# Layer norm statistics on ScalarE instead of the vector engine, for three of four token groups

## The chip, the cores and the metric

The kernel runs on one core of a Trainium2 chip. The core has a matmul engine (TensorE, called PE in the profile, with its weight loads as PEld), a vector engine (VectorE, DVE), a scalar engine (ScalarE, ACT), GpSimd (POOL) and SyncE (SP), which here only issues transfers. Each engine runs its own list of instructions in order; semaphores tie the lists together. The metric is the device time of one execution in microseconds.

## The reference

x has 32 batches of 64 tokens with 512 features. Two residual layers follow one another; the change concerns the layer norm at the head of the first. Cut to what matters:

```python
def _layernorm(x, axis=-1, eps=1e-05):
    m = jnp.mean(x, axis=axis, keepdims=True)
    v = jnp.var(x, axis=axis, keepdims=True)
    return (x - m) / jnp.sqrt(v + eps)
...
# attention: 32 query heads, 8 key/value heads of 128, rotary q and k, 64 tokens a batch
q = (query @ Wq); k = (key @ Wk); v = (value @ Wv)
logits = MAX_ATTN_VAL * jnp.tanh(einsum(q, k) * ATTN_MULT / MAX_ATTN_VAL)
weights = softmax(where(mask, logits, -1e30))
attn @ Wo
...
x = x + xattn(_layernorm(x), ctx, ctx, mask, Wq, Wk, Wv, Wo)
x = x + ffn(_layernorm(x), ...)
```

Only q depends on the normalised x; k and v come from the context.

## The kernel before, in words

The 2048 tokens are 16 tiles of 128, in four groups of 512 (NG = 4, TPG = 4 tiles a group). x stays in SBUF as x_res for the whole kernel. Each float32 operand of a large matmul is split into a high and a low half in float16, and three products of halves are summed in PSUM.

There are 32 bodies, one for each pair of key/value head and group. Body n finishes the attention of pair n (scores, tanh, exponentials, mask, sums, probabilities, values) and computes q, k and v of pair n+1. Group 0 and group 1 are normalised and transposed in the start, ahead of body 0; group 2 is normalised in body 0 (`ln=2`) and group 3 in body 1 (`ln=3`), as `walk` says. From body 2 on there is no layer norm of this kind until the feed-forward part, which has its own statistics.

The order on each engine is written out by hand. The layer norm of a group passes through these steps:

- DVE, `statistics(g)`: wait for x, four `bn_stats` (L1251) and four `bn_aggr` (L1258) into mv. In the start it stands between `v_low(0)` and the rotation of q head 0 (`rotate_q`, L1276 to L1284); in bodies 0 and 1 at the head of the body.
- GpSimd, `inverse_root(g)`: variance plus epsilon, negated mean, power -0.5, and their product, into rstd and shift_n (L1106 to L1111). Behind it in GpSimd's list stand `q_low` (the low half of q, L1122), `rotated_q` (the sum of a rotation, L1127) and the low half of the context (L1117).
- ACT, `normalise(g, tiles)`: xn = x * rstd + shift_n (L817). In the start two tiles go before `q_high(0, 1)` and two after it; in the bodies all four go after `q_high(m, 0)`.
- PE, `transpose_x(g)` (L462), tile by tile, or for group 3 `transpose_last_x` (L475), which waits for all four tiles; the transposes land in PSUM.
- ACT, `xt_high` (L807), then DVE, `xt_low` (L1271), make the halves of xT, from which q is projected (L374).

The waits that tie DVE to the rest: `rotate_q(m, h)` waits for the q matmuls and for `q_low` two heads earlier; `k_low(0)` waits for `k_high(0)` on ACT, which waits for the sum on GpSimd. PE does `score(n, f)` only when all `q_low` of the pair are done, and starts the q matmuls of body 0 when DVE has read the k of pair 1. In body 0 PE fills its waits with `keep_warm` matmuls whose result nobody reads, and then waits for `xt_low(ln)` before `values(n, 0)`.

Of the kernel before, what the change touches and what calls it, by code (L numbers as in the profile page):

```python
# [8 lines left out]
ALU = mybir.AluOpType  # L9
ACT = mybir.ActivationFunctionType  # L10
AX_X = mybir.AxisListType.X

P = 128
# [7 lines left out]
TPG = GROUP // P  # L21
# [57 lines left out]
def xattn_ffn_kernel(nc, x, ctx_t, mask_t, weights, consts, ffn_w, out):  # L79
    with ExitStack() as stack:  # L80
        def sb(name, shape, dt=F32):
            return stack.enter_context(nc.sbuf_tensor(name, shape, dt))

        def sem(name):
            return stack.enter_context(nc.semaphore(name))
# [36 lines left out]
        mneg = sb("mneg", [P, TPG])  # L122
        shift_n = sb("shift_n", [P, TPG])
        pow_e = sb("pow_e", [P, TPG])
        ident = consts_sb[:, C_ID:C_ID + P]
        ones = consts_sb[:, C_ONES:C_ONES + P]

# [54 lines left out]
        mask_f, mask_n, mask_ok = sem("mask_f"), sem("mask_n"), sem("mask_ok")  # L182
        ln_v, ln_pow, ln_x, ln_xd = sem("ln_v"), sem("ln_pow"), sem("ln_x"), sem("ln_xd")
        ln_arg, ln_shift = sem("ln_arg"), sem("ln_shift")
        xt_ps, xt_hi, xt_lo = sem("xt_ps"), sem("xt_hi"), sem("xt_lo")
        q_ps, k_ps, v_ps = sem("q_ps"), sem("k_ps"), sem("v_ps")
        q_read, k_read = sem("q_read"), sem("k_read")
# [600 lines left out]
        def _(act):  # L788
# [3 lines left out]
            def ctx_high(g, at=0, n=PART, half=0):  # L792

                act.wait_ge(c_in[g], 16 * (half + 1 if g == NG - 1 else 1))
                if g == 2:
                    act.wait_ge(c0_even, KC // 2)
                    act.wait_ge(c0_odd, KC // 2)
                elif g == NG - 1:
                    act.wait_ge(ctx_split, 2)
                nc.scalar.copy(cT[:, 2 * PART * g + at:2 * PART * g + at + n],  # L800
                               ctx_raw[g][:, at:at + n] if g < NG - 1 else c_raw[:, :]).then_inc(ctx_hi, 1)
# [8 lines left out]
            def normalise(g, tiles):  # L810

                act.wait_ge(ln_shift, g + 1)
                wait(act, xt_ps, KC * g)
                for p in tiles:
                    if g == 0:
                        act.wait_ge(x0_in[p], 16)
                    nc.scalar.activation(xn[:, p, :], x_res[:, TPG * g + p, :], ACT.Identity,  # L817
                                         bias=shift_n[:, p:p + 1], scale=rstd[:, p:p + 1]).then_inc(ln_x, 1)

            def q_high(m, h):  # L820
                act.wait_ge(*q_rotated(m, h))
                wait(act, scores, 2 * m)
                nc.scalar.copy(qT[:, 0, h, :], rot_c[:, h % 2, :]).then_inc(q_hi, 1)  # L823
# [54 lines left out]
            xt_high(0)  # L878
            v_high(0)
            ctx_high(1, 0, PART // 2)  # L880
            ctx_high(1, PART // 2, PART // 2, 1)
            q_high(0, 0)
            normalise(1, (0, 1))
            q_high(0, 1)
            normalise(1, (2, 3))
            k_high(0)
            xt_high(1, (0, 1))
            q_high(0, 2)
# [60 lines left out]
            def body(n, ln=None):  # L949
# [2 lines left out]
                capped_exponentials(n)  # L952
                if ln == 2:
                    split_first_hi(4)
                if ln == NG - 1:
                    ctx_high(2)
                if n in TWO_CHUNKS:
                    split_chunk_hi(late_chunk(n) - 1)
                if n == 2:
# [136 lines left out]
        def _(pool):  # L1096
            nc.gpsimd.memset(pow_e[:, :], -0.5).then_inc(ln_pow, 1)
            pool.wait_ge(ln_pow, 1)

            def inverse_root(g):  # L1100
                pool.wait_ge(ln_v, 2 * TPG * (g + 1))
                if g > 0:
                    pool.wait_ge(*normalised(g - 1, TPG - 1))
                if g == 1:
                    pool.wait_ge(*normalised(0, 1))
                nc.gpsimd.tensor_scalar(veps[:, :], mv[:, :, 1], LN_EPS, None, ALU.add).then_inc(ln_arg, 1)  # L1106
                nc.gpsimd.tensor_scalar(mneg[:, :], mv[:, :, 0], -1.0, None, ALU.mult).then_inc(ln_arg, 1)
                pool.wait_ge(ln_arg, 2 * g + 2)
                nc.gpsimd.tensor_tensor(rstd[:, :], veps[:, :], pow_e[:, :], ALU.pow).then_inc(ln_pow, 1)
                pool.wait_ge(ln_pow, g + 2)  # L1110
                nc.gpsimd.tensor_tensor(shift_n[:, :], mneg[:, :], rstd[:, :], ALU.mult).then_inc(ln_shift, 1)  # L1111
# [39 lines left out]
            pool.wait_ge(mask_ok, 4)  # L1151
            nc.gpsimd.tensor_scalar(mask01[:, :], mask01[:, :], 1.0, None, ALU.add).then_inc(mask_ok, 1)
            ctx_low(1, 0, PART // 2)
            ctx_low(1, PART // 2, PART // 2, 1)
            inverse_root(1)
            q_low(0, 0)
            rotated_q(0, 1)
            rotate_sum(k_rot_pair(0), k_read, 1).then_inc(k_rot_pool, 1)
# [30 lines left out]
            def body(n, ln=None):  # L1189
                m = n + 1  # L1190
                mask_keys(n)
                if ln is not None:
                    inverse_root(ln)
                if n == 2:
                    ctx_low(NG - 1, PART // 2, PART // 2, 1)
                first = carries(n, FFN_FIRST)
# [43 lines left out]
        def _(dve):  # L1240
# [12 lines left out]
            def variance(g):  # L1253
                base = 2 * TPG * g
                wait(dve, ln_shift, g)
                for p in range(TPG):
                    dve.wait_ge(ln_v, base + p + 1)
                    nc.vector.bn_aggr(mv[:, p, :], bn[:, p, :]).then_inc(ln_v, 1)  # L1258

            def statistics(g):  # L1260
                dve.wait_ge(x_in[g], 16)
                for p in range(TPG):
                    tile_statistics(g, p)
                variance(g)

            def xt_low(g, chunks=range(KC)):
                banks = xt_banks if g < NG - 1 else (*pv_ps, *pv_ps)
# [98 lines left out]
            split_first_lo(3)  # L1366
            xt_low(0)
            v_low(0)
            statistics(1)
            dve.wait_ge(mask_ok, 5)  # L1370
            rotate_q(0, 0)
            rotate_q(0, 1)
# [108 lines left out]
            def body(n, ln=None):  # L1481
# [3 lines left out]
                if first is not None:  # L1485
                    open_statistics(first, range(TPG))
                    open_variance(first)
                if ln is not None:
                    statistics(ln)
                if n == 0:  # L1490
                    k_low(1)
                for h in range(QPK):
# [217 lines left out]
```

## Time and profile before

| | us |
|---|---|
| median of 3 runs | 1114.1 (1112.87 to 1114.65) |
| the profiled execution | 1115.54 |
| its span, first to last instruction | 1113.7 |
| PE busy | 1070.3 (96%) |
| DVE busy | 875.7 (79%) |
| ACT busy | 386.7 (35%) |
| GpSimd busy | 461.6 (41%) |

Times in the rows are counted from the start of the span. A busy share is a mean over the whole span; what happens in one stage is read from the timeline of that stretch. The granted clock is a share of PE's full clock: 1.00 is 2.4 GHz and 0.50 is 1.2 GHz.

### The profile page before, as it was taken

What the parts mean: (1) busy time and instruction counts of PE and PEld (TensorE: products, weight loads), DVE (VectorE), ACT (ScalarE), POOL (GpSimd) and SP (SyncE); (2) the same over time, 40 slices, a digit from 0 to 9 for tenths busy, and PEclk for the clock granted to TensorE, in tenths of its full rate; (3) what the DMA queues carried; (4) which work ended last, traced back from release to release, by engine and by line L of the source; (5) the groups of instructions that cost most, each with busy time, mean ns of one, the idle gap of its engine ahead of it and who ended that gap; (6) DMA issues with size and microseconds to landing.
All of it is one profiled execution on the core that took longest, in us unless ns stands there. A gap on an engine that the chain in (4) does not pass through costs nothing.

```text
span 1113.7 us, 18610 instructions
## 1 busy us (share of the span) xinstructions
PE 1070.3 (96%) x7512; PEld 564.7 (51%) x7512; DVE 875.7 (79%) x1298; ACT 386.7 (35%) x665; POOL 461.6 (41%) x377
## 2 busy tenths in 40 slices
PE   8988999999999999999999999999999999999886
PEld 6554555455555555555544555555454454454443
DVE  6978887877788878878777778788768767768587
ACT  4555322233333333333232333333323323332324
POOL 4664444443433344443444333344434333433415
PEclk9989999999999999999999999999999999999998
DMA  9101201111111211111111111111200000000004
GB/s 371 48 18 55 67 23 41 44 44 44 44 42 36 67 34 44 44 43 31 33 44 44 44 44 43 35 44 63 79 20 21 20 1 20 20 2 20 20 1 151
DMA packets 45860, 53.13 MB, mean 48 GB/s; under 512 B 3792, under 2 KB 37200, under 8 KB 45136
## 3 DMA queue, kind: packets, MB, share of 16 engines
q1 hardware_dynamic: 44336, 49.65, 13.6%
q10 hardware_dynamic: 1440, 2.30, 0.6%
q8 instruction: 59, 0.97, 0.4%
q14 instruction: 25, 0.20, 0.1%
HBM read 47.48 MB, written 4.46 MB: 47 GB/s over the span
## 4 chain that ended last, share of the span: by engine, by line
PE 75%; DVE 17%; ACT 2%; issue 2%; POOL 2%; DMA 1%; ACTq 0%; DVEq 0%; SPq 0%
PE proj_ps L374 37%; PE out_ps L374 25%; PE pv_ps L445 4%; DVE rot_s L1279 4%; PE score_ps L423 3%; PE score_ps L431 2%; DVE rot_c L1276 2%; DVE rot_c L1284 2%; PE pv_ps L374 1%; DVE attn L1245 1%; DVE xn L1410 1%; DVE rden_c L1318 1%; DMA m_u<-mask_t_dram 1%; DVE bn L1394 1%; DVE x_res L1338 1%
## 5 line engine op out<-in xcount | busy, mean ns | idle before, releaser
L374 PE MATMUL out_ps<-w,attn 128*128 128x512 f16 x1536 | 352.7, 380 | 0.2 <-DVE w L1245 0.2
L374 PE MATMUL proj_ps<-xT,w 128*128 128x512 f16 x1524 | 350.6, 380 | 2.0 <-DVE rden L1279 1.1
L374 PEld LDWEIGHTS out_ps<-w,attn 128*128 128x128 f16 x1536 | 150.0, 98 | 183.0 <-issue 5.1
L374 PEld LDWEIGHTS proj_ps<-xT,w 128*128 128x128 f16 x1524 | 141.8, 98 | 178.4 <-issue 19.9
L1122 POOL TENSOR_TENSOR qT<-rot_c,qT 128x512 f16<-128x512 f32 x128 | 149.0, 1164 | 154.9 <-ACT qT L823 154.9
L1276 DVE TENSOR_TENSOR rot_c<-proj_ps,cos_q 128x512 f32<-128x512 f32 x128 | 87.7, 685 | 148.0 <-PE proj_ps L374 147.8
L1168 POOL TENSOR_TENSOR e<-e,mask 128x512 f32<-128x512 f32 x64 | 80.8, 1284 | 238.0 <-ACT e L947 238.0
L1279 DVE TENSOR_TENSOR rot_s<-proj_ps,sin_q 64x512 f32<-64x512 f32 x256 | 176.1, 688 | 3.4
L839 ACT CAST prob<-e 128x512 f16<-128x512 f32 x64 | 39.5, 618 | 350.1 <-POOL e L1173 350.1
L1173 POOL TENSOR_TENSOR e<-e,rden 128x512 f32<-128x512 f32 x64 | 81.1, 1267 | 187.0 <-DMA rden<-rden_d 187.0
L1284 DVE TENSOR_TENSOR rot_c<-rot_c,rot_s 128x512 f32<-128x512 f32 x155 | 138.7, 895 | 5.4
L823 ACT CAST qT<-rot_c 128x512 f16<-128x512 f32 x128 | 78.8, 616 | 164.1 <-DVE rot_c L1284 161.7
L1245 DVE SCALAR_TENSOR_TENSOR attn<-pv_ps,attn 128x512 f16<-128x512 f32 x128 | 82.2, 684 | 26.3 <-ACT attn L845 25.1
L1338 DVE SCALAR_TENSOR_TENSOR x_res<-out_ps,x_res 128x512 f32<-128x512 f32 x128 | 87.4, 683 | 12.4 <-PE out_ps L374 12.1
L374 PE MATMUL proj_ps<-w,cT 128*128 128x128 f16 x1536 | 93.2, 221 | 0.0
L374 PEld LDWEIGHTS proj_ps<-w,cT 128*128 128x128 f16 x1536 | 87.9, 99 | 6.8 <-issue 6.7
L1177 POOL TENSOR_TENSOR prob<-e,prob 128x512 f16<-128x512 f32 x64 | 84.9, 1326 | 3.2 <-ACT prob L839 3.2
L374 PE MATMUL proj_ps<-cT,w 128*128 128x512 f16 x372 | 85.4, 379 | 0.0
L845 ACT ACTIVATE attn<-pv_ps 128x512 f16<-128x512 f32 x128 | 69.2, 592 | 45.2 <-PE pv_ps L445 45.2
L445 PE MATMUL pv_ps<-prob,v 64*128 64x256 f16 x768 | 54.3, 275 | 13.1 <-DVE xT L1271 6.1
L1318 DVE RECIPROCAL rden_c<-score_ps 128x128 f32<-128x128 f32 x64 | 60.6, 947 | 0.0
L374 PEld LDWEIGHTS proj_ps<-cT,w 128*128 128x128 f16 x372 | 36.2, 98 | 43.4
(210 smaller groups left out, 914.8 us busy)
## 6 DMA issues: line engine op xcount, KB each, us to landing
w_raw<-weights_dram SPq DMA_DIRECT2D x28, 640.0 KB, 3.9
rden<-rden_d SPq DMA_DIRECT2D x128, 128.0 KB, 2.9
x_res<-x_dram SPq DMA_DIRECT2D x3, 1024.0 KB, 18.0
out_dram<-x_res SPq DMA_DIRECT2D x12, 256.0 KB, 2.0
w<-weights_dram SPq DMA_DIRECT2D x2, 640.0 KB, 12.6
cT<-ctx_t_dram SPq DMA_DIRECT2D x4, 256.0 KB, 5.3
x_res<-x_dram ACTq DMA_DIRECT2D x4, 256.0 KB, 5.5
cT<-ctx_t_dram SPq DMA_DIRECT2D x1, 1024.0 KB, 13.6
```

The lines of the kernel that those rows point to most:

```text
L374: last = nc.tensor.matmul(out_ap, a, b, start=i == 0, stop=i == len(terms) - 1)
L445: last = nc.tensor.matmul(pv_ps[j][:, cols], v[rows, a, 2 * f + pp, :], prob[rows, b, f, cols], start=i == 0, stop=i == 2)
L823: nc.scalar.copy(qT[:, 0, h, :], rot_c[:, h % 2, :]).then_inc(q_hi, 1)
L1122: nc.gpsimd.tensor_tensor(qT[:, 1, h, :], rot_c[:, h % 2, :], qT[:, 0, h, :], ALU.subtract).then_inc(q_lo, 1)
L1168: nc.gpsimd.tensor_tensor(by_batch(e[:, f, :]), by_batch(e[:, f, :]), over_batches(mask01[:, :]), ALU.mult).then_inc(masked, 1)
L1173: nc.gpsimd.tensor_tensor(e[:, f, :], e[:, f, :], rden[:, f, :], ALU.mult).then_inc(probs, 1)
L1177: nc.gpsimd.tensor_tensor(prob[:, 1, f, :], e[:, f, :], prob[:, 0, f, :], ALU.subtract).then_inc(p_lo, 1)
L1245: return nc.vector.scalar_tensor_tensor(out=dst, in0=src, scalar=scale, in1=hi, op0=ALU.mult, op1=ALU.subtract)
L1276: nc.vector.tensor_tensor(by_batch(pair[0]), by_batch(bank[:, :]), over_batches(cos), ALU.mult)
L1279: last = nc.vector.tensor_tensor(by_batch(pair[1][to, :]), by_batch(bank[of, :]), over_batches(sin[of, :]), ALU.mult)
L1284: return nc.vector.tensor_tensor(pair[0], pair[0], pair[1], ALU.add)
L1338: nc.vector.scalar_tensor_tensor(out=tile, in0=out_ps[p % 2][:, :], scalar=1.0 / (A_SCALE * W_SCALE), in1=tile, op0=ALU.mult, op1=ALU.add) ...
```

## The change

For groups 1, 2 and 3 the sum of x over a row and the sum of (x - mean)^2 come from two ACT passes over each tile, whose main output goes to xn as scratch and whose accumulator goes to x_sum or x_sq. GpSimd makes the negated mean out of the sums between the two passes, and the inverse root and the shift after them. `statistics` leaves DVE for these groups; group 0 keeps its old form. In the start, all four normalising tiles of group 1 now come after `q_high(0, 1)`.

```diff
+            def row_sums_of_x(g):
+                act.wait_ge(x_in[g], 16)
+                act.wait_ge(xt_ps, KC * g)
+                for p in range(TPG):
+                    nc.scalar.activation(xn[:, p, :], x_res[:, TPG * g + p, :], ACT.Identity,
+                                         accum_out=x_sum[:, p:p + 1]).then_inc(ln_sum, 1)
+            def row_squares_of_x(g):
+                act.wait_ge(ln_mean, g)
+                for p in range(TPG):
+                    nc.scalar.activation(xn[:, p, :], x_res[:, TPG * g + p, :], ACT.Square, bias=mneg[:, p:p + 1],
+                                         accum_out=x_sq[:, p:p + 1]).then_inc(ln_sq, 1)
...
             ctx_high(1, 0, PART // 2)
+            row_sums_of_x(1)
             ctx_high(1, PART // 2, PART // 2, 1)
+            row_squares_of_x(1)
             q_high(0, 0)
-            normalise(1, (0, 1))
             q_high(0, 1)
-            normalise(1, (2, 3))
+            normalise(1, range(TPG))
             k_high(0)
...
                 if ln == 2:
                     split_first_hi(4)
+                if ln is not None:
+                    row_sums_of_x(ln)
                 if ln == NG - 1:
                     ctx_high(2)
+                if ln is not None:
+                    row_squares_of_x(ln)
...
+            def negative_mean(g):
+                pool.wait_ge(ln_sum, TPG * g)
+                nc.gpsimd.tensor_scalar(mneg[:, :], x_sum[:, :], -1.0 / HID, None, ALU.mult).then_inc(ln_mean, 1)
+            def inverse_root_of_squares(g):
+                pool.wait_ge(ln_sq, TPG * g)
+                nc.gpsimd.tensor_scalar(veps[:, :], x_sq[:, :], 1.0 / HID, LN_EPS, ALU.mult, ALU.add).then_inc(ln_arg, 1)
+                pool.wait_ge(ln_arg, g + 2)
+                nc.gpsimd.tensor_tensor(rstd[:, :], veps[:, :], pow_e[:, :], ALU.pow).then_inc(ln_pow, 1)
+                pool.wait_ge(ln_pow, g + 2)
+                nc.gpsimd.tensor_tensor(shift_n[:, :], mneg[:, :], rstd[:, :], ALU.mult).then_inc(ln_shift, 1)
...
             ctx_low(1, 0, PART // 2)
+            pool.wait_ge(ln_xd, 2)
+            negative_mean(1)
             ctx_low(1, PART // 2, PART // 2, 1)
-            inverse_root(1)
+            inverse_root_of_squares(1)
...
                 if ln is not None:
-                    inverse_root(ln)
+                    negative_mean(ln)
+                    inverse_root_of_squares(ln)
...
             v_low(0)
-            statistics(1)
             dve.wait_ge(mask_ok, 5)
...
-                if ln is not None:
-                    statistics(ln)
                 if n == 0:
                     k_low(1)
```

## Rows read from the trace of the kernel before

**Rows 1.** The page: PE, and the chain that ended last, by engine.
```profile
PE 1070.3 (96%) x7512; PEld 564.7 (51%) x7512; DVE 875.7 (79%) x1298; ACT 386.7 (35%) x665; POOL 461.6 (41%) x377
...
PE 75%; DVE 17%; ACT 2%; issue 2%; POOL 2%; DMA 1%; ACTq 0%; DVEq 0%; SPq 0%
```

**Rows 2.** Timeline, DVE: start us, busy us, line, operation, out<-in, shape, count.
```profile
21.53 2.46 DVE L1251 BATCH_NORM_STATS2 bn<-x_res 128x6 f32<-128x512 f32 x4
...
24.19 0.66 DVE L1276 TENSOR_TENSOR rot_c<-proj_ps,cos_q 128x512 f32<-128x512 f32 x1
...
36.18 1.53 DVE L1284 TENSOR_TENSOR rot_c<-rot_c,rot_s 128x512 f32<-128x512 f32 x1
...
48.10 0.69 DVE L1284 TENSOR_TENSOR rot_c<-rot_c,rot_s 128x512 f32<-128x512 f32 x1
...
59.89 1.74 DVE L1284 TENSOR_TENSOR rot_c<-rot_c,rot_s 128x512 f32<-128x512 f32 x1
61.56 1.27 DVE L1271 TENSOR_TENSOR xT<-out_ps,xT 128x512 f16<-128x512 f32 x2
```

**Rows 3.** Timeline, ACT; in brackets the idle time before it and its releaser.
```profile
27.01 0.62 ACT L823 CAST qT<-rot_c 128x512 f16<-128x512 f32 x1 [4.24 <-DVE rot_c L1284]
...
44.44 0.83 ACT L790 ACTIVATE w<-w 128x768 f16<-128x768 f32 x1
48.83 0.62 ACT L823 CAST qT<-rot_c 128x512 f16<-128x512 f32 x1 [3.56 <-DVE rot_c L1284]
49.35 2.93 ACT L817 ACTIVATE xn<-x_res,shift_n,rstd 128x512 f32<-128x512 f32 x4
...
73.33 1.93 ACT L800 CAST cT<-xT 128x2048 f16<-128x2048 f32 x1
...
78.33 2.93 ACT L817 ACTIVATE xn<-x_res,shift_n,rstd 128x512 f32<-128x512 f32 x4
```

**Rows 4.** Timeline, GpSimd (POOL).
```profile
28.43 1.16 POOL L1122 TENSOR_TENSOR qT<-rot_c,qT 128x512 f16<-128x512 f32 x1
...
47.28 0.23 POOL L1106 TENSOR_SCALAR veps<-mv 128x4 f32<-128x4 f32 x1
...
47.90 1.04 POOL L1109 TENSOR_TENSOR rstd<-veps,pow_e 128x4 f32<-128x4 f32 x1
```

**Rows 5.** Timeline, TensorE (PE).
```profile
21.82 1.03 PE L519 MATMUL proj_ps<-xT,w 128*128 128x512 f16 x4
...
42.25 2.75 PE L374 MATMUL proj_ps<-xT,w 128*128 128x512 f16 x12 [1.10 <-DVE rden L1279]
...
62.89 1.46 PE L445 MATMUL pv_ps<-prob,v 64*128 64x256 f16 x12 [3.78 <-DVE xT L1271]
64.29 4.80 PE L374 MATMUL proj_ps<-w,cT 128*128 128x128 f16 x48
...
82.05 1.04 PE L475 MATMUL pv_ps<-consts_sb,xn 128*128 128x128 f32 x8
...
99.67 0.83 PE L445 MATMUL pv_ps<-prob,v 64*128 64x256 f16 x12 [2.30 <-DVE xT L1271]
100.43 2.85 PE L374 MATMUL proj_ps<-w,cT 128*128 128x128 f16 x48
...
1078.95 5.23 PE L764 MATMUL pv_ps<-cT,xT 128*64 128x512 f32 x8 [4.53 <-DVE cT L1582]
```

**Rows 6.** Windows: busy us by engine, then PE's granted clock, DMA share, GB/s.
```profile
62.00:64.00 2.00, 1.11 (x12) 0.75 (x12) 0.83 (x2) 0.81 (x2) 1.11 (x2) 0.50 0.00 0
...
1079.00:1080.00 1.00, 1.00 (x2) 0.38 (x3) 1.00 (x3) 0.98 (x3) 0.00 (x0) 0.50 0.00 0
```

**Rows 7.** Groups of ACT by line: busy us, mean ns | idle before, releaser.
```profile
L907 ACT ACTIVATE c_raw<-c_raw 128x512 f32<-128x512 f32 x4 | 2.5, 629 | 0.1
...
L903 ACT ACTIVATE c_raw<-score_ps,xT 128x512 f32<-128x512 f32 x2 | 1.4, 690 | 16.0 <-PE score_ps L374 16.0
...
L1055 ACT ACTIVATE gate<-gate 128x12 f32<-128x12 f32 (+1 forms) x2 | 0.4, 210 | 1.7 <-DVE gate L1601 1.7
```

More of the change, by code:

```diff
@@ L124, in xattn_ffn_kernel @@
         pow_e = sb("pow_e", [P, TPG])
+        x_sum = sb("x_sum", [P, TPG])
+        x_sq = sb("x_sq", [P, TPG])
         ident = consts_sb[:, C_ID:C_ID + P]
@@ L184, in xattn_ffn_kernel @@
         ln_arg, ln_shift = sem("ln_arg"), sem("ln_shift")
+        ln_sum, ln_mean, ln_sq = sem("ln_sum"), sem("ln_mean"), sem("ln_sq")
         xt_ps, xt_hi, xt_lo = sem("xt_ps"), sem("xt_hi"), sem("xt_lo")
@@ L1098, in _ @@
             pool.wait_ge(ln_pow, 1)
+            def negative_mean(g):
[8 more added lines that the diff above has]
+                nc.gpsimd.tensor_tensor(shift_n[:, :], mneg[:, :], rstd[:, :], ALU.mult).then_inc(ln_shift, 1)
             def inverse_root(g):
                 pool.wait_ge(ln_v, 2 * TPG * (g + 1))
[L1102 to L1105, printed above, removed]
                 nc.gpsimd.tensor_scalar(veps[:, :], mv[:, :, 1], LN_EPS, None, ALU.add).then_inc(ln_arg, 1)
@@ L1258, in variance @@
                     nc.vector.bn_aggr(mv[:, p, :], bn[:, p, :]).then_inc(ln_v, 1)
[L1260 to L1264, printed above, removed]
             def xt_low(g, chunks=range(KC)):
```

## The prediction

> **What bounds the kernel now.** I read the page first: TensorE (PE) is busy 96% of the span, and the chain that ended last is 75% PE and 17% VectorE (DVE) [rows 1]. So a change off PE's path is worth nothing, and whatever holds PE up costs its full length. All three edited places lie in the first 90 us, so I read each engine's timeline there. In this stretch PE is not yet the only bound: at 42.25 and 62.89 it sits idle until DVE is done [rows 5].
>
> Group 1, the start: the statistics hold DVE from 21.53 to 24.19, where the rotation of q head 0 begins [rows 2], though its matmuls end at 21.82 + 1.03 = 22.85 [rows 5]. Group 2, body 0: the same work follows after PE has got going at 42.25, and PE waits at 62.89 for the last low half of xT, which DVE writes from 61.56 [rows 2, 5]. Group 3, body 1: its statistics hold nothing that PE waits for; PE runs through to the transposes of xn at 82.05 [rows 5], and the normalised tiles were ready, 78.33 + 2.93 = 81.26 [rows 3].
>
> **What is removed.** Three times 2.7 us of DVE. In the start DVE could use 24.19 - 22.85 = 1.3 of it (below that its q is not there); in body 0 about 1.0, for then it waits for the next q; in body 1 nothing. GpSimd keeps four small operations a group; the negated mean only moves ahead. No DMA moves, no queue of SP or POOL for transfers is passed; the wait for x passes to ScalarE, and x is there, for DVE began at 21.53 without a wait.
>
> **What is added.** Eight ScalarE (ACT) passes of 128x512 a group, three groups. The trace has no accumulating pass. The sums are nearest to the plain Square, 0.63 us; the squares, with a bias per partition, to the Identity with one, 0.69 [rows 7]. Back to back such passes start about 0.1 sooner than they end: four normalising passes of 0.80 take 2.93 [rows 3], so 0.52 and 0.60 each. Below: the accumulator costs nothing, four sums 2.2, four squares 2.55. Above: a read after each, at the price of the smallest ACT operation, 0.21 [rows 7], with a small margin and no overlap, 3.5 and 3.95. I take a read of 0.2 partly overlapped, 3.0 and 3.4, nearer the upper end because a sum has to leave the engine somehow.
>
> The Trainium skill's "VectorE: DVE Perf Modes" (Two Vector instructions with no wait between them) calls an operation of that engine that writes out its accumulator two instructions. No row here shows whether ScalarE does so; by it the upper end would be the sum, without it the lower one.
>
> Between the passes come two round trips: negated mean about 0.4 (0.23 plus handing over), then add and power, 0.23 + 1.04 [rows 4], a shift about as short as the add, and their gaps, 1.65 from the last square to the normalising. No table load is added: Square already runs late in the kernel beside Tanh and Exp.
>
> **Does ACT hide it?** ACT idles 4.24 us before q_high at 27.01 and 3.56 at 48.83 [rows 3], and less than that in body 1. Each place now gets 6.4 us of passes, and the inverse root, which before ran beside ACT's idle time, starts only after them. It does not fit in any of the three.
>
> **Start.** ACT: sums 21.75 to 24.75, second context half to 25.7, squares to 29.1. GpSimd stands at the wait for the squares, and q_low(0,0), the sum of q head 1 and that of k queue behind it. Root to 30.85, where q_low(0,0) began at 28.43 [rows 4]: +2.4. Between q_high(0,1) and k_high now stand all four normalising tiles in place of two; two are half of the 2.93 at 49.35: +1.4 [rows 3]. Against that, the sum of q head 3 on DVE no longer meets GpSimd: 1.53 [rows 2] becomes 0.7, -0.8. The rest of the chain (k_low, q head 3, xT low, k rotation, PE at 42.25) keeps its length. Start: +3.0; the 1.3 that DVE gains is lost here, since it must wait for q_low(0,0) before q head 2. Bounds from the passes: +1.35 to +4.05.
>
> **Body 0.** In times with that 3.0: split ends near 48.2 (44.44 + 0.83 + 3.0), sums to 51.2, squares 51.65 to 55.05, root to 56.8, normalising to 59.8 where it ended at 49.35 + 2.93 = 52.3 [rows 3]. PE stands from 54.7 until the first tile at 57.6. Transposes to 60.25, q head 3 to 62.85, DVE's products to 65.2, the sum, two low halves (1.2) and then PE's values. The sum takes 0.69 at 48.10 and 1.74 at 59.89 [rows 2]: PE's values start at 67.2 or 68.25 against 62.89, +4.3 or +5.35. I take +5.0 for start and body 0 together, bounds +1.7 and +7.1 (the passes count twice).
>
> Of that sum the row shows that the slow one ran beside a GpSimd multiplication; "SBUF — State Buffer" of the Trainium skill (Who interferes with whom) says that a VectorE instruction with two SBUF inputs contends with GpSimd's reads. By the rule, as GpSimd would again be multiplying there, the sum is 5.35; without it 4.3.
>
> **What comes back there.** Before the 62.89 values PE had idled 3.78 us, the granted clock fell to 0.50 [rows 6], and values and v took 1.46 + 4.80 us against 0.83 and 2.85 at 1.00 later [rows 5]: 2.6 us. In the new order the fillers after q head 3 end about 66, so the idle is only 1 to 2 us, and 2.30 us of idle at 99.67 did not slow the v matmuls behind it, the 2.85 at 100.43 [rows 5]. I book -2.6, with 0 as the other end (the new idle of 2.9 us before the transposes could slow PE instead).
>
> **Body 1**, on the old times, since all is shifted alike: sums 73.33 to 76.3, the context split 1.93, squares 78.2 to 81.65, root to 83.4, normalising to 86.35. PE's transposes of group 3 wait for all four tiles: 86.4 instead of 82.05 [rows 5], +4.35, bounds +2.7 and +5.4. Nothing gives it back: PE's next matmuls feed DVE, which runs without a break to the values at 99.67. Behind GpSimd's wait stand q_low(2,0), the context's low half and the probabilities; they slide about 4 us too, under PE's own stall. An idle of 4.35 us lies between those of 3.78 and, before 1078.95, 4.53 [rows 5], and behind both the clock stands at 0.50 [rows 6]. The 3.8 us of PE work that follow cost up to 3.8 more; I take +1.5, with 0 below.
>
> **Sum.** 5.0 - 2.6 + 4.35 + 1.5 = +8.25. After body 1 the bodies repeat at PE's pace and the end is untouched. The profiled execution took 1115.5, which becomes 1123.8; it lies 1.4 above the median of the runs shown (1114.1), so the forecast is 1122.4.
>
> **Rivals.**
> 1. Half speed twice. The idle before body 0's transposes, followed by transposes at the pace of the normalising, also lowers the clock; q head 3 then takes double and nothing comes back: 1125.0. For it: 2.9 us of idle is near the 3.78 that brought a fall; against it: it is nearer the 2.30 that brought none [rows 5].
> 2. Dear accumulation: the upper ends, 7.1 - 2.6 + 5.4 + 1.5 = 11.4, and a further 2.6 if the clock falls twice, 1125.5 to 1128.
> 3. Free accumulation: the lower ends, 1.7 - 2.6 + 2.7 = +1.8, and no fall of the clock: 1115.9, no difference that can be measured. For it: no row has a price for the read.
> 4. Faster: DVE's late start was the path, and ACT's idle takes the passes. Then 1.3 + 1.0 of DVE and the 2.6 of half speed come back, 1109 to 1110. It decides where the eight passes and the 0.94 of the context half fit into about 4.2 us, 0.4 a pass; every 128x512 row of ACT is above 0.5 even back to back.
>
> **How the numbers follow.** Forecast 0.45 (own range 1119.5 to 1125), rival 1 0.28, rival 2 0.12, rival 3 0.12, rival 4 0.03. 1116.5 to 1128 leaves out half of rival 3, rival 4 and the top of rival 2. Within 0.2% (2.2 us, about what a measurement of this kernel can tell from no change): two thirds of rival 3, 0.08; faster 0.03; slower 0.89.
>
> **What would show it.** Right: DVE without the statistics, q_high(0,0) near 29 and PE's first matmul of body 0 near 45 instead of 42.25; normalising of group 2 ending about 7 us later, of group 3 with PE idle over 3 us ahead of its transposes, released by ACT; the 0.50 stretch gone from the v matmuls of body 0 and found after the idle of body 1. The passes' own rows decide the sizes. It is wrong if the passes cost 0.4 or less, if PE reaches those transposes without idling, or if the later bodies change their length.

## The result, and the profile after

The changed kernel takes 1123.01 us (median of 4 runs, 1122.42 to 1124.46); the kernel before, timed beside it, takes 1114.38 (1112.87 to 1117.06). The ratio is 1.0076, 95% interval 1.0058 to 1.0093: slower. The forecast was 1122.4. Timed once more later, beside the last experiments, the changed kernel took 1121.67 (8 runs), ratio 1.0068 [1.0043, 1.0093].

The total came out close, but not every term behind it. The waits behind ACT's passes cost less than forecast, and the fall of PE's clock in body 1 cost more than forecast in this profile and about what was forecast in a second one. The terms that the two profiles show make 6.2 and 4.5 us of the forecast's 8.25, so part of the closeness is luck. The profile of the changed kernel (profiled execution 1122.87, span 1120.2 us) goes through it stage by stage.

First its page: busy time, share and instructions of each engine, then the chain that ended last, by engine.

```profile
PE 1072.1 (96%) x7512; PEld 562.9 (50%) x7512; DVE 865.1 (77%) x1274; ACT 401.8 (36%) x713; POOL 462.2 (41%) x377
...
PE 71%; DVE 17%; ACT 5%; issue 3%; POOL 2%; DMA 2%; ACTq 0%; SPq 0%; DVEq 0%
```

DVE lost 10.6 us of work and ACT gained 15.1 [rows 1]; ACT loads its function tables three times in both kernels, so none was added. DVE's share of the chain stayed at 17%, and ACT's rose from 2 to 5%: the work left an engine whose share of the path did not fall, and went to one whose share rose.

ACT's timeline in the changed kernel (start us, busy us, line, operation, out<-in, shape, count; in brackets the idle time before it and its releaser), with one sum and one square of body 0:

```profile
47.31 0.61 ACT L828 ACTIVATE xn<-x_res 128x512 f32<-128x512 f32 x1
47.83 0.18 ACT L828 ACTIVATION_READ_ACCUMULATOR xn<-x_res 128x1 f32 x1
47.92 0.61 ACT L828 ACTIVATE xn<-x_res 128x512 f32<-128x512 f32 x1
...
50.20 0.72 ACT L835 ACTIVATE xn<-x_res,mneg 128x512 f32<-128x512 f32 x1 [0.35 <-POOL mneg L1125]
50.83 0.19 ACT L835 ACTIVATION_READ_ACCUMULATOR xn<-x_res,mneg 128x1 f32 x1
50.93 0.71 ACT L835 ACTIVATE xn<-x_res,mneg 128x512 f32<-128x512 f32 x1
...
54.84 2.93 ACT L820 ACTIVATE xn<-x_res,shift_n,rstd 128x512 f32<-128x512 f32 x4 [1.20 <-POOL shift_n L1133]
...
83.44 2.93 ACT L820 ACTIVATE xn<-x_res,shift_n,rstd 128x512 f32<-128x512 f32 x4 [1.55 <-POOL shift_n L1133]
```

These rows settle the disputed price. Each pass is followed by a read of the accumulator as an instruction of its own, 0.18 to 0.23 us. Behind a sum it starts 0.52 us into the pass, and the next pass starts 0.09 after it: the pitch is 47.92 - 47.31 = 0.61 for a sum and 50.93 - 50.20 = 0.73 (0.70 between the others) for a square. Without the read, by the overlap of the normalising passes, it would be some 0.52 and 0.60 (an estimate); so the read adds about 0.1 us to each. Four sums take 2.45 to 2.58, four squares 2.83 to 2.95. Normalising starts at 54.84 and 83.44, where it started at 49.35 and 78.33 [rows 3].

PE's timeline in the changed kernel:

```profile
33.64 0.41 PE L465 MATMUL out_ps<-consts_sb,xn 128*128 128x128 f32 x2 [2.96 <-ACT xn L820]
...
44.39 2.75 PE L377 MATMUL proj_ps<-xT,w 128*128 128x512 f16 x12 [0.34 <-DVE rden L1307]
...
55.80 0.41 PE L465 MATMUL out_ps<-consts_sb,xn 128*128 128x128 f32 x2 [2.00 <-ACT xn L820]
...
66.34 0.83 PE L448 MATMUL pv_ps<-prob,v 64*128 64x256 f16 x12 [2.15 <-DVE xT L1299]
67.11 2.85 PE L377 MATMUL proj_ps<-w,cT 128*128 128x128 f16 x48
...
86.51 1.94 PE L478 MATMUL pv_ps<-consts_sb,xn 128*128 128x128 f32 x8 [3.44 <-ACT xn L820]
...
88.97 4.29 PE L377 MATMUL proj_ps<-xT,w 128*128 128x512 f16 x12
93.10 2.75 PE L377 MATMUL out_ps<-w,attn 128*128 128x512 f16 x12
...
105.89 0.83 PE L448 MATMUL pv_ps<-prob,v 64*128 64x256 f16 x12 [1.40 <-DVE xT L1299]
```

In all three places where a group is transposed PE now waits for ACT's xn: 2.96, 2.00 and 3.44 us, where it had run through. The first of these waits does not itself set when body 0 begins; that goes through DVE, as its rows below show. Following PE against [rows 5]: body 0's q matmuls 44.39 for 42.25, +2.14; the values 66.34 for 62.89, +3.45. Then 2.58 come back, because the values and v take 0.83 + 2.85 in place of 1.46 + 4.80 (each measured to the next start). The transposes of group 3 come at 86.51 for 82.05, +4.46, of which 0.87 was there before, so +3.59 is new. Behind them everything runs at half pace until 93.10, which was 85.97: +7.13, so the half clock costs 2.67. The values at 105.89 stand for 99.67, +6.22; 0.9 has come back on the way. From body 3 to body 24 most bodies last 30.08 us, as before; there and in the later, longer ones small losses differ from execution to execution.

The granted clock in windows of the changed kernel (busy us of PE, PEld, DVE, ACT and POOL, the granted clock, DMA share, GB/s), to set against [rows 6]:

```profile
32.00:42.00 10.00, 8.36 (x48) 6.57 (x49) 6.88 (x11) 7.14 (x12) 6.02 (x6) 0.83 0.01 2
...
66.00:67.00 1.00, 0.66 (x12) 0.50 (x12) 0.29 (x1) 0.26 (x1) 0.67 (x1) 1.00 0.00 0
...
86.00:88.00 2.00, 1.49 (x7) 1.52 (x8) 0.00 (x0) 0.37 (x1) 2.00 (x1) 0.50 0.00 0
88.00:90.00 2.00, 2.00 (x14) 0.69 (x13) 0.90 (x1) 0.21 (x1) 1.76 (x2) 0.50 0.00 0
```

The stretch at half clock has left the v matmuls of body 0 and stands behind the idle time of body 1, as forecast. A fall that the forecast did not have comes in the start, behind the 2.96 us of idle time: 0.83 over 32 to 42 us is a loss of 1.7, where the kernel before has 1.00. It held up nothing that this profile shows, for DVE runs without a break from 36.15 to 44.97, and PE's q matmuls at 44.39 wait for DVE.

GpSimd's timeline in the changed kernel, answering to [rows 4], and DVE's, answering to [rows 2]:

```profile
29.75 1.15 POOL L1153 TENSOR_TENSOR qT<-rot_c,qT 128x512 f16<-128x512 f32 x1
...
53.22 0.19 POOL L1129 TENSOR_SCALAR veps<-x_sq 128x4 f32<-128x4 f32 x1 [3.04 <-ACT xn L835]
...
63.28 1.26 POOL L1206 TENSOR_TENSOR e<-e,rden 128x512 f32<-128x512 f32 x1
...
95.48 1.77 POOL L1206 TENSOR_TENSOR e<-e,rden 128x512 f32<-128x512 f32 x1 [2.21 <-DMA rden<-rden_d]
```

```profile
23.03 0.69 DVE L1304 TENSOR_TENSOR rot_c<-proj_ps,cos_q 128x512 f32<-128x512 f32 x1 [1.34 <-PE proj_ps L522]
...
31.01 0.69 DVE L1304 TENSOR_TENSOR rot_c<-proj_ps,cos_q 128x512 f32<-128x512 f32 x1 [1.03 <-POOL qT L1153]
...
36.15 0.69 DVE L1336 TENSOR_TENSOR kT<-rden,kT 128x512 f16<-128x512 f32 x1 [3.05 <-ACT kT L846]
...
63.33 1.76 DVE L1312 TENSOR_TENSOR rot_c<-rot_c,rot_s 128x512 f32<-128x512 f32 x1
...
95.43 0.69 DVE L1312 TENSOR_TENSOR rot_c<-rot_c,rot_s 128x512 f32<-128x512 f32 x1
```

DVE starts the first rotation 1.16 us earlier (23.03 for 24.19) and loses it again: it waits 1.03 for q_low(0,0), which stands behind GpSimd's wait for the squares. Then it waits 3.05 for the high half of k, which on ACT now stands behind all four normalising tiles. These rows are of the kernel before: the same step, and two rows of body 1 (DVE, then GpSimd) that are needed further down.

```profile
33.44 0.70 DVE L1308 TENSOR_TENSOR kT<-rden,kT 128x512 f16<-128x512 f32 x1 [0.20 <-ACT kT L828]
...
88.30 1.60 DVE L1284 TENSOR_TENSOR rot_c<-rot_c,rot_s 128x512 f32<-128x512 f32 x1
...
88.20 1.16 POOL L1177 TENSOR_TENSOR prob<-e,prob 128x512 f16<-128x512 f32 x1
```

So the low half of k comes 36.15 - 33.44 = 2.71 us later. The inverse roots start only after the squares, with GpSimd idle for 3.04 before that of group 2.

### How executions are compared

Two executions of one kernel differ by some 2 us, so the experiments are read in two ways. One is the profile's start of the score matmuls of body 3 on PE, the first place behind all edited work: 134.95 in the kernel before, 141.42 in the changed one, +6.47. The other is the timed executions; each comes with its span and its mean granted clock. Span times (1 - clock) estimates the time that a lower clock costs if PE always has work. "Rest" is what else the mean span differs by. One execution of the kernel before (2142.03 us) and one of half_rows (1233.68) lie far outside all others and are left out.

| kernel | median us | ratio to before [95%] | body 3, profile | mean span | of it clock | rest |
|---|---|---|---|---|---|---|
| changed_again | 1121.67 | 1.0068 [1.0043, 1.0093] | +4.67 | +7.1 | +2.5 | +4.6 |
| g1_only | 1118.25 | 1.0028 [1.0008, 1.0049] | +0.85 | +2.5 | +1.4 | +1.0 |
| g2_only | 1116.60 | 1.0011 [0.9995, 1.0027] | +0.84 | +1.1 | -0.1 | +1.1 |
| g3_only | 1120.26 | 1.0048 [1.0031, 1.0065] | +4.04 | +5.3 | +2.4 | +2.9 |
| all_filled | 1122.80 | 1.0067 [1.0040, 1.0094] | +4.01 | +7.3 | -0.4 | +7.7 |
| all_early3 | 1118.65 | 1.0051 [1.0032, 1.0069] | +0.29 | +4.5 | +2.9 | +1.6 |
| half_rows | 1117.16 | 1.0020 [1.0003, 1.0037] | +1.26 | +2.4 | +0.1 | +2.3 |
| no_stats | 1112.22 | 0.9983 [0.9968, 0.9999] | -4.81 | -2.2 | -0.7 | -1.5 |
| before_filled | 1117.12 | 1.0022 [1.0007, 1.0036] | -3.77 | +2.6 | +0.6 | +2.0 |
| before_filled_again | 1114.30 | 0.9999 [0.9979, 1.0019] | -2.17 | 0.0 | -0.6 | +0.6 |
| g2_early_filled | 1113.16 | 0.9990 [0.9973, 1.0006] | -3.93 | -1.2 | -0.7 | -0.5 |
| g2_early | 1113.89 | 0.9989 [0.9972, 1.0005] | -3.64 | -1.7 | -0.6 | -1.1 |

The clock column has two weaknesses. It counts falls that hold nothing up: the five profiles with group 1's full passes on ACT (the changed kernel twice, g1_only, all_filled, all_early3) all have the loss of 1.7 us in the start. And in every profile 5 to 11 us of the lost clock, summed over windows of 5 us, lie behind 1000 us, after all edited work.

The profile of the kernel before is itself one execution: its clock of 0.989 means some 12.3 us lost, where its 89 timed executions lost 10.8 on the mean. So the point that the profile column counts from may be up to 1.5 us late; whether that loss lies ahead of body 3 is not shown. The timed columns are the judges of the total; the profile is for the place and the mechanism.

### The profile page after: what moved, and what is told of

It reads as the page before. It is cut to its first block, busy times and chain, and to the rows that moved or that the text cites. A ratio compares the mean times of both kernels' runs of the same rounds, so it can differ in the third digit from the quotient of the medians.

```text
span 1120.2 us, 18631 instructions
## 1 busy us (share of the span) xinstructions
PE 1072.1 (96%) x7512; PEld 562.9 (50%) x7512; DVE 865.1 (77%) x1274; ACT 401.8 (36%) x713; POOL 462.2 (41%) x377
## 3 DMA queue, kind: packets, MB, share of 16 engines
HBM read 47.48 MB, written 4.46 MB: 46 GB/s over the span
## 4 chain that ended last, share of the span: by engine, by line
PE 71%; DVE 17%; ACT 5%; issue 3%; POOL 2%; DMA 2%; ACTq 0%; SPq 0%; DVEq 0%
PE proj_ps L377 36%; PE out_ps L377 23%; PE pv_ps L448 4%; DVE rot_s L1307 4%; PE score_ps L426 3%; DVE rot_c L1304 2%; DVE rot_c L1312 2%; PE score_ps L434 2%; PE pv_ps L377 2%; DVE attn L1279 1%; DVE xn L1437 1%; DMA m_u<-mask_t_dram 1%; ACT xn L835 1%; POOL qT L1153 1%; DVE bn L1421 1%
## 5 line engine op out<-in xcount | busy, mean ns | idle before, releaser
L1312 DVE TENSOR_TENSOR rot_c<-rot_c,rot_s 128x512 f32<-128x512 f32 x155 | 136.4, 880 | 5.4
L1366 DVE SCALAR_TENSOR_TENSOR x_res<-out_ps,x_res 128x512 f32<-128x512 f32 x128 | 87.4, 683 | 10.9 <-PE out_ps L377 10.6
```

The costliest lines, as they stand in the source:

```text
L1312: return nc.vector.tensor_tensor(pair[0], pair[0], pair[1], ALU.add)
L1366: nc.vector.scalar_tensor_tensor(out=tile, in0=out_ps[p % 2][:, :], scalar=1.0 / (A_SCALE * W_SCALE), in1=tile, op0=ALU.mult, op1=ALU.add) ...
```

## The experiments

**One group at a time.** A set says which groups take their statistics on ACT (here group 1, for g1_only; {2} in g2_only, {3} in g3_only); the others keep DVE's `statistics`. Without group 1 in the set, the normalising order of the start stays as it was.

```diff
+ACT_STATS = frozenset({1})
...
             def row_sums_of_x(g):
+                if g not in ACT_STATS:
+                    return
...
+            def statistics(g):
+                if g in ACT_STATS:
+                    return
...
```

> Only group 1's statistics on ScalarE, groups 2 and 3 as before. Theory (late xn): what costs is the time by which the normalised tiles come later on PE's path, read group by group from the two traces; PE's first q matmuls of body 0 were 2.14 us later (44.39 against 42.25), and the two bodies keep that shift: +2.2 us over before, about 1116.6. Rival (ScalarE's work): the 15.4 us of added ScalarE passes cost alike wherever they stand, a third of the 8.6 us loss each: +2.9, 1117.3. Rival (half speed): nearly all is PE at the lower clock after idling, and the start's idle is followed by nothing that PE is late for: +0 to +0.5.

> Only group 2's statistics on ScalarE. Late xn: body 0 itself adds 3.45 - 2.14 = +1.3 us to the start of the values, and the v matmuls after them no longer run at half clock, -2.6: together -1.3, about 1113.1, a little faster than before; +1.3 if PE's idle still lowers the clock there. ScalarE's work: +2.9, 1117.3. Half speed: -2.6 to 0.

> Only group 3's statistics on ScalarE. Late xn: PE idles 3.6 us before the transposes of group 3 and then runs at half clock for 2.7 us more, less 0.9 that DVE gives back: +5.4, about 1119.8; the largest of the three groups. ScalarE's work: +2.9, 1117.3. Half speed: +2.7 alone, 1117.1.

Group 1 alone gives 1.0028, or 3.1 us: its interval holds the 2.2 of "late xn" as well as the 2.9 of "ScalarE's work", and leaves out "half speed" (0 to 0.5). Group 2 alone gives 1.0011, no difference that can be measured: the expected gain of 1.3 us lies outside the interval, the loss of 1.3 inside, and the rival's 2.9 barely inside. Group 3 alone gives 1.0048, the expected 5.4 us, and both rivals lie outside. The three add to 0.87%, the whole change has 0.76 and 0.68%: within the intervals the parts add up. By the middle values and in the profiles (+4.04 by body 3) the largest part is group 3, where DVE's work had all but hidden behind PE. PE of g3_only in body 1:

```profile
85.43 1.94 PE L488 MATMUL pv_ps<-consts_sb,xn 128*128 128x128 f32 x8 [3.44 <-ACT xn L830]
...
87.89 3.18 PE L387 MATMUL proj_ps<-xT,w 128*128 128x512 f16 x12
```

The same 3.44 us of idle time released by ACT, and the same transposes at half clock, although nothing was done to groups 1 and 2. PE of g2_only in body 0:

```profile
53.62 0.41 PE L475 MATMUL out_ps<-consts_sb,xn 128*128 128x128 f32 x2 [2.02 <-ACT xn L830]
...
56.55 3.77 PE L387 MATMUL proj_ps<-xT,w 128*128 128x512 f16 x12
...
64.44 0.83 PE L458 MATMUL pv_ps<-prob,v 64*128 64x256 f16 x12 [0.99 <-DVE xT L1326]
```

Here the idle time of 2.02 us ahead of the transposes did lower the clock: q head 3 takes 3.77 in place of 2.75. This is the fall that the first rival (half speed in body 0 too) named, in one execution of one kernel; after nearly the same idle time, 2.00, the changed kernel kept the full clock. At the values the idle time is down to 0.99 and the clock full.

**PE kept busy ahead of group 3's transposes.** Twelve fillers whose result nobody reads, behind a wait for the PSUM bank that they write.

```diff
                         pe.wait_ge(a_lo, 2 * n)
+                        pe.wait_ge(rden_ok, 2 * n + 1)
+                        keep_warm(12, score_ps[0], 2 * P)
                         transpose_last_x((0, 1))
```

> The changed kernel with twelve matmuls that nobody reads in PE's idle time ahead of group 3's transposes. They end before the tiles are ready. Late xn with half speed as its second part: the clock stays at 1.00 there and 2.6 us come back, 1120.4, the idle itself stays. Half speed as the whole: most of the 8.6 us comes back, under 1117. ScalarE's work: no change, 1123.0.

PE in body 1 of all_filled:

```profile
82.96 2.84 PE L529 MATMUL score_ps<-ones_m 128*128 128x128 f32 x24
86.47 1.09 PE L478 MATMUL pv_ps<-consts_sb,xn 128*128 128x128 f32 x8 [0.67 <-ACT xn L822]
...
87.86 2.76 PE L377 MATMUL proj_ps<-xT,w 128*128 128x512 f16 x12
```

The fillers hold the clock: transposes and q head 2 run at full pace, and body 1 is 2.27 us shorter than in the changed kernel (38.18 for 40.45). So in the profile the 2.67 was indeed the clock behind the idle time. The timed runs gained nothing, 1122.8, where 1120.4 was expected; six runs leave both open (1.0040 to 1.0094, and 1120.4 would be 1.0054), but the rival's "no change" is what the median shows. Their clock is better by some 3 us than the changed kernel's (-0.4 for +2.5 in the table), and the rest is worse by as much. Where that rest lies the runs do not show; in the profiled execution of all_filled the bodies from 3 to 31 took 1.7 us longer than in that of the changed kernel, some of it at the round trip of the reciprocals through memory. This stays open.

**Group 3's sums moved into body 0.** Same 24 passes, but the sums and the negated mean of group 3 come in body 0 behind the high halves of group 2, and its squares at the head of body 1, ahead of the context split.

```diff
                     xt_high(ln, (0, 1))
+                    row_sums_of_x(NG - 1)
...
-                if ln is not None:
+                if ln == 2:
                     row_sums_of_x(ln)
+                if ln == NG - 1:
+                    row_squares_of_x(ln)
                 if ln == NG - 1:
                     ctx_high(2)
...
                 if n == 0:
+                    negative_mean(NG - 1)
                     split_last_lo()
...
```

> The changed kernel with the same 24 passes on ScalarE, but group 3's sums and negated mean moved into body 0 (behind the high halves of group 2's xT) and its squares ahead of the context split in body 1. Late xn: normalising of group 3 ends near 82.5, before PE is there, so the idle, the half clock behind it and what DVE gave back all go: -5.3, about 1117.6; the scores of body 3 come at about 136 instead of 141.4. ScalarE's work: the same passes, so no change, 1123.0. Half speed as the whole: -2.7.

ACT in body 1 of all_early3, then PE:

```profile
78.97 2.94 ACT L820 ACTIVATE xn<-x_res,shift_n,rstd 128x512 f32<-128x512 f32 x4
```

```profile
82.55 1.04 PE L478 MATMUL pv_ps<-consts_sb,xn 128*128 128x128 f32 x8
```

The normalising starts at 78.97 for 83.44, without a wait for GpSimd; PE does not idle; body 1 takes 34.79 for 40.45 us. In the profile the loss of body 1 thus came from where the passes stood, not from how many there are. The timed runs recover about half of the 5.3 us expected, 1.0051 for 1.0068 to 1.0076 (mean span +4.5 for +7.1), and the intervals overlap: the gain is clear in the profile's body 1, and only likely in the total. The profiled execution was the fastest of the seven (span 1113.6, their mean 1117.1), so its +0.29 is not the typical case.

**Half of each row.** The passes read 256 of 512 columns.

```diff
-nc.scalar.activation(xn[:, p, :], x_res[:, TPG * g + p, :], ACT.Identity,
+nc.scalar.activation(xn[:, p, 0:HID // 2], x_res[:, TPG * g + p, 0:HID // 2], ACT.Identity,
...
-nc.scalar.activation(xn[:, p, :], x_res[:, TPG * g + p, :], ACT.Square, bias=mneg[:, p:p + 1],
+nc.scalar.activation(xn[:, p, 0:HID // 2], x_res[:, TPG * g + p, 0:HID // 2], ACT.Square, bias=mneg[:, p:p + 1],
```

> The changed kernel with the 24 accumulating passes over 256 of the 512 columns; this leaves out half of every row from the statistics of groups 1 to 3, all else is as in the changed kernel. Theory (the passes are serial work ahead of the normalising, and from group 3 on PE waits for them one to one): each pass costs about 0.21 us less, a pitch of about 0.40 for a sum and 0.49 for a square, so the normalising of group 3 ends about 1.7 us earlier, PE's idle time ahead of its transposes falls from 3.44 to about 1.7 us, and the stretch at half clock behind it shrinks or goes. Scores of body 3 start between 137 and 139 (141.42 in the changed kernel, 134.95 before), and the time is 3 to 5 us below the changed kernel. Rival (ScalarE's share of the loss is its added work, wherever it lies): 24 passes by 0.12 us, 2.9 us. Rival (the loss is the round trips to GpSimd and the moved order, not the passes): body 3 at 141 and the time of the changed kernel.

ACT in body 0 of half_rows, then PE in body 1:

```profile
45.63 0.40 ACT L828 ACTIVATE xn<-x_res 128x256 f32<-128x256 f32 x1
45.93 0.19 ACT L828 ACTIVATION_READ_ACCUMULATOR xn<-x_res 128x1 f32 x1
46.02 0.40 ACT L828 ACTIVATE xn<-x_res 128x256 f32<-128x256 f32 x1
```

```profile
81.05 1.06 PE L478 MATMUL pv_ps<-consts_sb,xn 128*128 128x128 f32 x8 [1.38 <-ACT xn L820]
```

The pitch is 0.39 to 0.40 for a sum and 0.49 to 0.51 for a square. The idle time ahead of group 3's transposes falls from 3.44 to 1.38 and the transposes run at full clock. Of these 2.06 us the passes gave 1.7, as expected, and a shorter shift on GpSimd (0.20 for 0.55) the rest. Body 3 starts at 136.21, a little earlier than the 137 to 139 expected, so the rival that has the loss in the round trips (body 3 at 141) is out. The median is 4.5 us below that of the changed kernel timed beside it, inside the expected 3 to 5; the mean span is 4.7 lower, 2.3 of clock and 2.3 of rest. Up to 1.7 of that clock can be the fall in the start, which the profile of half_rows does not have. The rival of 2.9 (ACT's added work wherever it lies) is 1.6 away, which the intervals of the two ratios don't exclude; against it speak the place of the gain in the profile and the profile of all_early3, which gains without taking any work away.

**No statistics at all, on any engine.**

```diff
             def statistics(g):
                 dve.wait_ge(x_in[g], 16)
-                for p in range(TPG):
-                    tile_statistics(g, p)
-                variance(g)
...
```

> The kernel before without the statistics of groups 1 to 3 on any engine: those groups are normalised with the statistics of group 0, so part of the layer norm is left out. It is the most that freeing the vector engine could bring. Late xn: 1.3 us in the start, 1.0 in body 0, nothing in body 1, and up to 2.6 where PE's idle before the values of body 0 becomes short enough to keep the clock: -2.3 to -4.9, 1109.5 to 1112. Rival (the vector engine bounds these stages): its 8.1 us come back in full, 1106.

PE of no_stats in body 0:

```profile
61.13 0.83 PE L445 MATMUL pv_ps<-prob,v 64*128 64x256 f16 x12 [1.85 <-DVE xT L1268]
```

This is what taking the statistics off DVE gives in this order of work if no other engine pays: 0.17% (0.01 to 0.32), 1112.22 us, just above the expected 1109.5 to 1112 and far from the 1106 of the rival. In its profile the scores of body 0 start at 39.81, no earlier than before (39.65); the gain is in body 0 (4.5, clock included), and body 1 gives 0.9. So the 1.3 us that the forecast let DVE use in the start were worth nothing even without any cost. Its "about 1.0" in body 0 was there and more (the values start at 61.13 for 62.89), and body 1 was not quite nothing.

**The kernel before with more fillers**, to ask what its own stretch at half clock was worth.

```diff
-WARM_UP, HOLD_SCORE, HOLD_VALUES = 30, 12, 14
+WARM_UP, HOLD_SCORE, HOLD_VALUES = 30, 12, 25
```

> The kernel before with 25 in place of 14 matmuls that nobody reads, in PE's idle ahead of the values of body 0. Half speed there costs 2.6 us by the trace of before: 1111.5 to 1112 if the clock now stays at 1.00; no change if the idle itself and not the clock was the cost.

> The kernel before with 25 in place of 14 filler matmuls ahead of the values in body 0, once more: its profile gained 3.77 us by body 3, its timed runs were 0.22% slower. Theory (the gain in the first bodies is real, and the timed runs differ from the profiled one by losses in later bodies that come and go): again scores of body 3 near 131; the ratio to the kernel before between 0.996 and 1.002. Rival (fillers cost something later in each execution): again body 3 near 131, the ratio again 1.002 or more.

PE of before_filled in body 0:

```profile
61.74 0.83 PE L445 MATMUL pv_ps<-prob,v 64*128 64x256 f16 x12 [0.29 <-DVE xT L1271]
62.50 2.85 PE L374 MATMUL proj_ps<-w,cT 128*128 128x128 f16 x48
```

In both profiles the clock holds at these values and body 3 starts earlier, by 3.77 and 2.17 (in the second, v of body 1 ran at half clock behind 2.42 us of idle time, and body 3 came at 132.78 and not near 131). In both sets of timed runs nothing is gained: 1.0022 and 0.9999; the 1111.5 to 1112 expected of the first was missed. The second set was to land between 0.996 and 1.002 by the theory, and did. The timed clocks tell part of the reason: 10.9 and 10.2 us lost, against 10.3 and 10.8 in the kernel before beside them. On the mean the fillers hardly change what the clock costs; the two profiled executions (0.992 and 0.994) are at the good end. So falls of the clock that one profile shows are not all there in a typical execution, or others take their place; which of the two, the runs don't tell.

**A version meant to beat both.** Only group 2 on ACT, its sums and negated mean in the start behind the high half of q head 3, its squares at the head of body 0; once with 24 fillers, once with the 14 of before. Against the kernel before:

```diff
+ACT_STATS = frozenset({2})
...
             q_high(0, 3)
+            row_sums_of_x(2)
...
             pool.wait_ge(mask_ok, 5)
+            negative_mean(2)
...
+                if ln is not None:
+                    row_squares_of_x(ln)
...
```

> A version meant to beat both: group 1 and 3 on the vector engine as before, group 2 on ScalarE with its sums in the start, where ScalarE idles, and its squares where the change has them; 24 filler matmuls before the values of body 0. Late xn: DVE begins q of body 0 about 1.0 us sooner and normalising of group 2 ends hardly later than before, so -1.0 beside the filled kernel before, -3.6 beside the kernel before, about 1110.5. ScalarE's work: +2.9 beside the filled kernel.

> Only group 2's statistics on ScalarE, its sums and negated mean in the start (behind the high half of q head 3), its squares at the head of body 0; groups 1 and 3 on DVE as before; 14 fillers as before. Theory (only body 0 has something to gain from DVE, and ScalarE hides the passes if half of them leave body 0): the normalising of group 2 ends within 1.5 us of before, PE reaches the values about 1 us sooner, and its idle time there decides the rest: if it is short enough for the clock to stay at 1.00, scores of body 3 start near 131 (134.95 before), the time is 1111 to 1113.5; if the clock falls as before, near 134 and 1113.5 to 1115. Rival (any pass of ScalarE in body 0 delays q_high and so PE): values at 63.5 or later, body 3 at 135.5, the time 1115 to 1116.

PE of g2_early in body 0, then ACT:

```profile
61.44 0.83 PE L458 MATMUL pv_ps<-prob,v 64*128 64x256 f16 x12 [2.30 <-DVE xT L1325]
62.20 2.85 PE L387 MATMUL proj_ps<-w,cT 128*128 128x128 f16 x48
```

```profile
38.25 0.62 ACT L839 ACTIVATE xn<-x_res 128x512 f32<-128x512 f32 x1
...
49.78 2.93 ACT L830 ACTIVATE xn<-x_res,shift_n,rstd 128x512 f32<-128x512 f32 x4 [1.21 <-POOL shift_n L1149]
```

The sums lie in ACT's idle time before 40.71, the normalising starts 0.43 later than before (49.78 for 49.35), PE reaches the values 1.45 earlier with the clock at full, and body 3 starts at 131.31: the places are as expected, and the rival (values at 63.5 or later) is out. The times are not: both versions time at 0.999, with 1 just inside the interval. The -3.6 us expected of the filled version lies outside its interval, and the other's 1113.89 is a little above the 1111 to 1113.5 expected. Neither can be called faster.

**The changed kernel once more.** No edit.

> The changed kernel as it is, beside the kernels of this call: scores of body 3 at 141.4, 6.5 us later than in the kernel before; the ratio between 1.005 and 1.009.

PE of this second profile in body 1:

```profile
86.11 1.94 PE L478 MATMUL pv_ps<-consts_sb,xn 128*128 128x128 f32 x8 [3.43 <-ACT xn L820]
...
88.56 3.00 PE L377 MATMUL proj_ps<-xT,w 128*128 128x512 f16 x12
91.41 2.75 PE L377 MATMUL out_ps<-w,attn 128*128 128x512 f16 x12
```

The ratio came within its range, body 3 at 139.62 did not (141.4 was expected). The waits repeat to the hundredth (3.43 for 3.44), the half clock behind them does not: q head 2 takes 3.00 here and 4.29 there, and the stretch costs 1.38 in place of 2.67 (91.41 - 85.97 = 5.44, less the 4.06 by which the transposes are late).

## Why the forecast held, and where it did not

- **The mechanism held.** DVE's statistics were mostly hidden, ACT's passes are not; the normalising comes late in all three groups and PE waits for it, in the start by way of DVE and the high half of k. In the profiles, one group at a time, half rows and the moved sums each moved PE's idle time as this says; the timed totals alone would leave "ScalarE's work" standing for all but group 3. The rival with the sign on the other side (ACT's idle time takes the passes) fails by its own condition: a pass would have had to cost 0.4 us, and costs 0.61 to 0.71.
- **The pitch of a pass was mis-sized.** Forecast 3.0 and 3.4 for four sums and four squares, measured 2.45 to 2.58 and 2.83 to 2.95: 1.0 too much a group; the forecast leaned to the upper bound (3.5 and 3.95), and the price lies nearer the lower (2.2 and 2.55). The reason given, that a sum has to leave the engine by a read of its own, was right; that the read would mostly add to the pass was not. What the Trainium skill says of another engine in "VectorE: DVE Perf Modes" (Two Vector instructions with no wait between them), that an operation which writes out its accumulator is two instructions, the trace shows for ACT: READ_ACCUMULATOR, 0.18 to 0.23. But of the read only about 0.1 is paid, as it overlaps the pass. "ScalarE: Activation LUTs" (What ACT_TABLE_LOAD costs) states an overlap of about 93 ns between back-to-back passes, and the normalising passes here agree (0.80 long, 2.93 for four, a pitch of 0.71). With the accumulator the pitch is the full length of a pass, as if that overlap were lost.
- **Start and body 0: +5.0 forecast, +3.45 in the profile.** The start gave +2.14 for +3.0: q_low(0,0) moved by 1.3 and not 2.4, which is the 1.1 of the cheaper passes, and the sum of q head 3 gave back 0.6 and not 0.8. Body 0 added 1.3 where 2.0 were forecast, again the passes. The slow sum was forecast as likely and came, 1.76 us at 63.33.
- **What comes back in body 0: -2.6 forecast, -2.58 in both profiles** of the changed kernel. Luck has a part: 1 to 2 us of idle time were booked, 2.15 and 2.14 came, and behind 2.20 the clock fell in two other profiles.
- **Body 1, the wait: +4.35 forecast, +3.59 measured** in both profiles, the passes and the context split (1.2 less), against a root 0.4 longer (its shift took 0.55).
- **Body 1, the clock: +1.5 forecast, +2.67 and +1.38 measured.** The forecast lies between two executions of one kernel.
- **"Nothing gives it back" was wrong by 0.9.** In the kernel before, the rotation's sum on DVE at 88.30 took 1.60 us, with a GpSimd multiplication begun at 88.20; in the changed one the same sum at 95.43 takes 0.69 and GpSimd's, begun 0.05 later, takes 1.77 for 1.26. "SBUF — State Buffer" of the Trainium skill (Who interferes with whom) says that such a pair contends and that the order of issue decides who waits; the two rows and the 1.76 at 63.33, where GpSimd began 0.05 ahead, agree.
- **The sum.** Forecast 5.0 - 2.6 + 4.35 + 1.5 = 8.25. First profile 3.45 - 2.58 + 3.59 + 2.67 - 0.9 = 6.2, second 3.05 - 2.58 + 3.59 + 1.38 - 0.9 = 4.5. Timed, 8.6 and 6.4 by the medians. The waits, booked at 9.35, measure 6.1 and 5.7 with the 0.9 taken off. The clock, booked at 1.5 - 2.6 = -1.1, measures +0.1 and -1.2. So the waits were booked too dear by over 3 us, in one profile a clock booked too cheap made up 1.2 of it, and the timed total lies nearer the forecast than the terms do: 1122.4 for 1123.0 and 1121.7 is closer than the reasoning earned. The clock column of the table (+2.5) can't fill the gap, as up to 1.7 of it is the fall in the start that held nothing up. What else the timed runs lose, the profiles don't locate. The forecast booked the 2.6 as returned because one profile of before showed it lost; why the timed runs gain less from it than the profiles stays open too (before_filled, all_filled).
- The rivals "half speed twice" and "dear accumulation" gave 1125 and more. The fall that the first names was seen once, in g2_only; the second is out by the measured pitch. "Free accumulation", 1115.9, was wrong in the other direction: even at the cheaper pitch the waits stand.

## What to carry to other kernels

Before work is moved to an idle engine, ask what it costs where it stands: with all statistics of the three groups removed this kernel gained 0.17%, so there was little for any placement to gain. An idle share of 65% is no room: eight serial passes of 0.6 to 0.7 us ahead of tiles that PE waits for showed up as PE's idle time, and passes that stand where ACT really idles, as group 2's sums in g2_early, cost nothing that could be measured. Read a clock loss in one profile as one draw, and take its size from the granted clocks of many executions, less the falls that hold nothing up.

## What the runs showed of the hardware that was not expected

- A ScalarE pass with an accumulator is two instructions, but a run of them costs only about 0.1 us more each than plain passes: pitch 0.61 for 512 columns, 0.70 with a bias per partition, 0.39 for 256 columns.
- After PE had idled 2.1 to 2.4 us ahead of the values, the granted clock fell to half in 3 of 14 cases over these profiles (idle 2.20, 2.20 and 2.42 us; not after 2.33); after 3.4 to 3.8 us, there or ahead of group 3's transposes, in 6 of 6. It also fell behind the 2.96 us in the start, in 5 of 5, and behind 2.0 us ahead of group 2's transposes in 1 of 5. Nearly the same wait thus cost nothing or up to 1.6 us of v matmuls (2.85 or 4.48 us).
- Where a DVE sum of two SBUF tiles and a GpSimd multiplication start within 0.1 us of each other, the one that starts first keeps its time: DVE 0.69 and GpSimd 1.77 (one case), or GpSimd 1.16 and 1.26 and DVE 1.60 and 1.76.
